# Last layer of a graph network: the mask is added by VectorE instead of TensorE

### What does this kernel compute?

```python
m = embs @ map_w.T + map_b
sem = m.reshape(b, s, h, dk).transpose(0, 2, 1, 3)            # 8 heads of 32
norm = jnp.maximum(jnp.linalg.norm(sem, axis=-1, keepdims=True), COS_EPS)
n = sem / norm
cos = jnp.einsum('bhsd,bhtd->bhst', n, n) * (~sm)
cos_adj = (cos > THRESHOLD)
scores = jnp.einsum('bhsd,bhtd->bhst', q, k) / jnp.sqrt(dk)
scores = jnp.where(sm, NEG, scores)                            # sm is the adjacency
p_attn = jax.nn.softmax(scores, axis=-1) * keep
adj = cos_adj * p_attn
Ax = jnp.einsum('hbst,hbtd->hbsd', adj_h, sem_h)
out = relu((Ax @ gcn_W.T) / (adj_h.sum(-1, keepdims=True) + 1.0))
x = layernorm(x + out)
```

### What does the change do?

VectorE adds the mask to the scores on their way out of PSUM into SBUF, and the maxima and the exponentials work on that copy. The mask matmuls and the bf16 identity go. GpSimd normalises m, in two operations, and makes the addition and the product of the output's scale around VectorE's reciprocal. The orders change on TensorE (pairs ahead of the transposes of x), ScalarE (k and the copy of gates ahead of m), VectorE (the two copies of gates, the output rows) and GpSimd (masks behind the scale).

```diff
+            def scale_sum(t, s):
+                gated, used = t * 2 + (1 + FULL), t + FREED
+                pool.compute_val(gated)
+                pool.compute_val(used)
+                for b in range(GB):
+                    pool.wait_ge(gate_ready[b][s], gated)
+                pool.wait_ge(scale_ready[s], used)
+                pool.tensor_tensor(rcp[s][:], gate_sum[s][:].rearrange("p b h -> p (b h)"),
+                                   row_sum[s][:].rearrange("p b h -> p (b h)"), ALU.add).then_inc(scale_step[s], 1)
+
+            def scale_kept(t, s):
+                full, used = t + FULL, t + FREED
+                pool.compute_val(full)
+                pool.compute_val(used)
+                pool.wait_ge(rcp_done[s], full)
+                pool.wait_ge(keep_ready[s], full)
+                pool.wait_ge(scaled_ready[s], used)
+                pool.tensor_tensor(total[s][:].rearrange("p (b h) -> p b h", b=GB),
+                                   rcp[s][:].rearrange("p (b h) -> p b h", b=GB),
+                                   keep[s][:].to_broadcast([P, GB, GH]), ALU.mult).then_inc(scale_ready[s], 1)
+
+            def normalised(t, s):
+                full = t + FULL
+                pool.compute_val(full)
+                pool.wait_ge(const_ready, 8)
+                pool.wait_ge(inv_norm_ready[s], full)
+                pool.tensor_scalar(flat["sq"][s], flat["sq"][s], INV_NORM_MAX, 1.0, ALU.min, ALU.mult).then_inc(bounded_ready[s], 1)
+                pool.wait_ge(bounded_ready[s], full)
+                pool.tensor_tensor(flat["m"][s], flat["sq"][s], flat["m"][s], ALU.mult).then_inc(n_ready[s], 1)
...
             def graph_masks(t, s):
-                landed, scaled, added = t * 16 + (ATTN_ITS * 16 + 16), t * 3 + FREED, t * 2 + FREED
+                landed, scaled, added = t * 16 + (ATTN_ITS * 16 + 16), t + FREED, t * 2 + (ATTN_ITS + FREED)
                 for count in (landed, scaled, added):
                     pool.compute_val(count)
-                pool.wait_ge(const_ready, 9)
+                pool.wait_ge(const_ready, 8)
                 pool.wait_ge(mask_loaded[s], landed)
-                pool.wait_ge(scale_step[s], scaled)
+                pool.wait_ge(scale_ready[s], scaled)
 
                 pool.tensor_scalar(keep[s][:], mask_raw[s][:, :, 0:1], -1.0, 1.0, ALU.mult, ALU.add) \
                     .then_inc(keep_ready[s], 1)
-                pool.wait_ge(max_ready[1][s], ATTN_ITS + FREED)
-                pool.wait_ge(g_pair_psum[s], added)
+                pool.wait_ge(const_ready, 8)
+                for p in range(2):
+                    pool.wait_ge(max_ready[p][s], added)
 
                 pool.tensor_scalar(mask_add[s][:], mask_raw[s], -MASKED, 0.0, ALU.mult, ALU.add) \
                     .then_inc(mask_ready[s], 1)
 
             def graph(before, now, nxt):
-                for s, other, summed in ((0, 1, before), (1, 0, now)):
-                    if nxt is not None:
-                        graph_masks(nxt, s)
-                    if now is not None:
-                        output_sum(now, s)
+                for s, other, ending, summed in ((0, 1, now, before), (1, 0, nxt, now)):
+                    if ending is not None:
+                        normalised(ending, other)
                     if summed is not None:
                         norm_rows(ATTN_ITS + summed, other)
+                    if now is not None:
+                        scale_sum(now, s)
+                        scale_kept(now, s)
+                    if nxt is not None:
+                        graph_masks(nxt, s)
+                    if now is not None:
+                        output_sum(now, s)
...
             def graph_pairs(t, s, half):
 
                 if half == 0:
-                    pe.wait_ge(mask_ready[s], ATTN_ITS + t + FULL)
                     emptied = (q_ready[s], ATTN_ITS + t), (k_ready[s], ATTN_ITS + t), (inv_norm_ready[s], t), \
                         (v_ready[s], ATTN_ITS + t)
                 else:
-                    emptied = (gt_ready[0][s], t * 2), (gt_ready[1][s], t * 3), None, None
-                for r in (range(4) if half == 0 else (2, 3, 0, 1)):
-                    if emptied[r] is not None:
-                        pe.wait_ge(emptied[r][0], emptied[r][1] + FULL)
-                    pe.matmul(psum[s][:, r, 0:GB * N].rearrange("p (b j) -> p b j", b=GB), ident_bf[:], mask_add[s][:],
-                              start=True, stop=True)
+                    pe.wait_ge(gt_ready[0][s], t * 2 + FULL)
+                    pe.wait_ge(gt_ready[1][s], t * 3 + FULL)
                 for left, right, base in ((qt, kt, 0), (m_rows, m_rows, GB * N)):
                     if half == 0 and left is m_rows:
                         pe.wait_ge(n_ready[s], t + FULL)
                     for b in range(GB):
                         for r in range(4):
+                            if half == 0 and left is qt and b == 0:
+                                pe.wait_ge(emptied[r][0], emptied[r][1] + FULL)
                             rows, cols = slice(r * DK, (r + 1) * DK), slice(b * N, (b + 1) * N)
                             last = pe.matmul(psum[s][:, r, base + b * N:base + (b + 1) * N], left[s][rows, half, cols],
-                                             right[s][rows, half, cols], start=False, stop=True, skip_group_check=True)
+                                             right[s][rows, half, cols], start=True, stop=True)
                 last.then_inc(g_pair_psum[s], 1)
...
                 for s, other, ending in ((0, 1, now), (1, 0, nxt)):
                     if now is not None:
                         transpose_gates(now, s, 1, 0)
+                    if ending is not None:
+                        graph_pairs(ending, other, 0)
                     if nxt is not None:
                         if not (led and s == 0):
                             graph_transpose_x(nxt, s)
-                    if ending is not None:
-                        graph_pairs(ending, other, 0)
                     if now is not None:
                         transpose_gates(now, s, 1, 1)
                         gated_values(now, s, 0)
...
             def graph_exps(t, s, half, p):
                 act.wait_ge(max_ready[p][s], ATTN_ITS + t * 2 + half + FULL)
-                if half == 0:
-                    act.wait_ge(y_ready[s], ATTN_ITS + t + FREED)
-                else:
-                    for a in range(2):
-                        act.wait_ge(gt_psum[a][s], t * 2 + half + FREED)
                 for q in range(2):
                     for b in range(GB):
                         i, h = q * GB + b, 4 * half + 2 * p + q
-                        last = act.activation(probs[s][:, p, i, :], psum[s][:, 2 * p + q, b * N:(b + 1) * N], ACT.Exp,
+                        last = act.activation(probs[s][:, p, i, :], probs[s][:, p, i, :], ACT.Exp,
                                               bias=neg_max[s][:, p * 4 + i:p * 4 + i + 1],
                                               accum_out=row_sum[s][:, b, h:h + 1])
                     last.then_inc(exp_ready[p][s], 1)
...
                     if nxt is not None:
                         m_square(nxt, s)
+                        graph_k(nxt, s)
+                    if ending is not None:
+                        gt1(ending, other, 0)
+                    if nxt is not None:
                         m_out(nxt, s)
-                    if ending is not None:
-                        gt1(ending, other, 0)
-                    if nxt is not None:
-                        graph_k(nxt, s)
                         inverse_norms(nxt, s)
...
-            def normalised(t, s):
-                dve.wait_ge(inv_norm_ready[s], t + FULL)
-                dve.scalar_tensor_tensor(flat["m"][s], flat["sq"][s], INV_NORM_MAX, flat["m"][s], ALU.min, ALU.mult) \
-                   .then_inc(n_ready[s], 1)
...
             def graph_maxima(t, s, half, p):
                 dve.wait_ge(g_pair_psum[s], t * 2 + half + FULL)
+                dve.wait_ge(mask_ready[s], ATTN_ITS + t + FULL)
+                if half == 0:
+                    dve.wait_ge(y_ready[s], ATTN_ITS + t + FREED)
+                for a in range(2):
+                    dve.wait_ge(gt_psum[a][s], t * 2 + half + FREED)
+                dve.tensor_tensor(probs_all[:, s, p * GF:(p + 1) * GF].rearrange("p (q f) -> p q f", q=2),
+                                  psum[s][:, 2 * p:2 * p + 2, 0:GB * N],
+                                  mask_add[s][:].rearrange("p b j -> p (b j)").unsqueeze(1).to_broadcast([P, 2, GB * N]),
+                                  ALU.add).then_inc(masked_ready[p][s], 1)
+                dve.wait_ge(masked_ready[p][s], ATTN_ITS + t * 2 + half + FULL)
                 dve.wait_ge(exp_ready[p][s], ATTN_ITS + (t * 2 + half) * 2 + FREED)
-                dve.tensor_reduce(neg_max[s][:, p * 4:(p + 1) * 4].rearrange("p (q b) -> p q b", q=2),
```

(68 more changed lines are left out.)

1 line of the change is left out of this document (removed).

### What did one profiled run look like?

The page is one execution under the profiler, slowest core; times in us unless marked ns, Lnnn a source line. Parts: engine busy times, 40 slices in busy tenths (PEclk is TensorE's granted clock), DMA queues, the critical chain, the costliest instruction groups (busy, mean ns, idle before and its releaser), DMA issues. The chain is left out here.

```text
span 2637.9 us, 93390 instructions
## 1 busy us (share of the span) xinstructions
PE 2603.5 (99%) x31916; PEld 2371.5 (90%) x31916; DVE 2083.0 (79%) x6042; ACT 2106.9 (80%) x7749; POOL 1031.6 (39%) x1549
## 2 busy tenths in 40 slices
PE   8999999999999999999999999999999999999997
PEld 8999999999999999999999999888888888888886
DVE  6777787887777777788777777778888888888886
ACT  6777777777777777777777777788888888888886
POOL 3444545454444444554545444412212212222222
PEclk9999999999999999999999999999999999999998
DMA  2222222222222212222122222112122122121121
GB/s 83 67 60 68 59 68 59 68 62 80 63 64 62 68 59 68 59 82 68 61 66 63 64 63 64 59 56 62 50 62 62 50 62 59 53 62 58 54 62 41
DMA packets 231552, 164.70 MB, mean 62 GB/s; under 512 B 79328, under 2 KB 231520, under 8 KB 231520
## 3 DMA queue, kind: packets, MB, share of 16 engines
q1 hardware_dynamic: 231520, 164.31, 21.2%
HBM read 97.14 MB, written 67.11 MB: 62 GB/s over the span
## 5 line engine op out<-in xcount | busy, mean ns | idle before, releaser
L833 ACT ACTIVATE probs_all<-probs_all,neg_max 128x128 f32<-128x128 f32 x1536 | 596.1, 389 | 12.9 <-DVE neg_max L1042 2.4
L383 POOL TENSOR_TENSOR probs_all<-probs_all,rcp 128x512 f32<-128x512 f32 x192 | 199.7, 1040 | 705.8 <-DVE rcp L1048 705.8
L924 ACT ACTIVATE probs_all<-psum,neg_max 128x128 f32<-128x128 f32 x1024 | 366.6, 393 | 60.4 <-DVE neg_max L1155 60.4
L1056 DVE COPY probs_t_all<-psum 128x512 f32<-128x512 f32 x192 | 132.9, 692 | 258.9 <-PE psum L521 258.7
L407 POOL TENSOR_SCALAR x_new<-y_sum,neg_mean,rstd 128x256 f32<-128x256 f32 x512 | 282.6, 559 | 137.4 <-ACT rstd L856 127.0
L489 PE MATMUL psum<-xt_hi,w_hi 128*128 128x256 f32 x1536 | 331.3, 297 | 2.1 <-DVE xt_lo L1027 2.1
L847 ACT ACTIVATE ot_hi<-psum 128x512 fp32r<-128x512 f32 x192 | 114.8, 598 | 263.8 <-PE psum L583 263.8
L489 PE MATMUL psum<-xt_hi,w_lo 128*128 128x256 f32 x1536 | 309.3, 283 | 0.0
L489 PE MATMUL psum<-xt_lo,w_hi 128*128 128x256 f32 x1536 | 308.7, 283 | 0.0
L1165 DVE SCALAR_TENSOR_TENSOR probs_all<-psum,probs_all 128x128 f32<-128x128 f32 x1024 | 246.7, 288 | 71.3 <-ACT probs_all L924 71.2
L833 ACT ACTIVATION_READ_ACCUMULATOR probs_all<-probs_all,neg_max 128x1 f32 x1536 | 287.5, 187 | 0.0
(11 more groups left out here) (115 smaller groups left out, 7197.1 us busy)
## 6 DMA issues: line engine op xcount, KB each, us to landing
x_mid<-x_new SPq DMA_DIRECT2D x192, 256.0 KB, 2.1
stage<-x_mid SPq DMA_DIRECT2D x192, 256.0 KB, 2.7
stage<-in_x SPq DMA_DIRECT2D x64, 256.0 KB, 2.7
x_keep<-x_mid SPq DMA_DIRECT2D x64, 256.0 KB, 3.0
out<-x_new SPq DMA_DIRECT2D x64, 256.0 KB, 2.1
mask_words<-in_adj SPq DMA_DIRECT2D x256, 32.0 KB, 2.3
raw_w<-in_attn_w SPq DMA_DIRECT2D x2, 1024.0 KB, 6.4
raw_w<-in_attn_w SPq DMA_DIRECT2D x2, 512.0 KB, 4.3
```

Of the source, the lines that this page charges most:

```text
L383: pool.tensor_tensor(probs[s][:, 0], probs[s][:, 0], rcp[s][:, 0:H].unsqueeze(2).to_broadcast([P, H, N]), ALU.mult).then_inc(probs_ready[0 ...
L833: last = act.activation(probs[s][:, b, h, :], probs[s][:, b, h, :], ACT.Exp, bias=neg_max[s][:, b * H + h:b * H + h + 1], accum_out=row_su ...
L924: last = act.activation(probs[s][:, p, i, :], psum[s][:, 2 * p + q, b * N:(b + 1) * N], ACT.Exp, bias=neg_max[s][:, p * 4 + i:p * 4 + i + ...
```

### How fast was the old version?

| | |
|---|---|
| median of 3 runs | 2639.55 us (2638.81 to 2641.72) |
| the profiled execution's own time | 2639.69 us |
| its span | 2637.9 us |
| TensorE busy over the span | 2603.5 us (99%) |
| VectorE | 2083.0 us (79%) |
| ScalarE | 2106.9 us (80%) |
| GpSimd | 1031.6 us (39%) |
| granted TensorE clock, mean | 0.996 of full speed |
| first and last mask matmul of the last layer | 1717.8 us, 2618.9 us |

### What was expected?

TensorE bounds the stage before, 14.21 us. After, VectorE's 13.3 us of work plus 1.05 us idle give 14.3 to 14.35 us, adding 3 to 8 us over 64 stages: 2643 us, range 2612 to 2665.

### What happened to the run time?

New time over old: 1.0182, so slower.

The kernel with the change takes 2687.59 us (median of 4 runs, 2686.62 to 2687.91) against 2640.02 us before (median of 4 runs, 2638.81 to 2641.72, the three of the table above and one more). The ratio is 1.0182, with a 95% interval of 1.017 to 1.0194: slower by 47.6 us. The forecast was 2643 us with a range of 2612 to 2665.

A forecast was written before the change was run, and what follows sets the result against it.

The forecast's parts named there:

- TensorE bounds the stage before, at 298.9 of 300 us busy.: Last layer before the change: TensorE, busy 298.9 of 300 us, was taken to set the stage of 14.21 us.
- TensorE is relieved by 1.06 us a stage, and alone it would allow 13.15 us.: Two groups of mask matmuls, 0.53 us each, leave TensorE; alone it would allow 13.15 us a stage, 68 us less in all.
- VectorE's work comes to 13.3 us a stage.: VectorE gains four additions, 2.75 us, and loses normalising m, 0.68 us, and about 0.35 us of small operations: 13.3 us.
- VectorE is idle for 1.05 us a stage.: Waits in VectorE's new order were put at 1.05 us a stage, giving stages of 14.3 to 14.35 us.
- the three waits that the forecast reckoned: VectorE idle about 0.15 us before the second half's copy, 0.55 before the first half's copy, 0.35 before the second half's pairs.
- 64 times 0.05 to 0.1 us is added.: Over the last layer's 64 stages, a slightly longer stage was said to add 3 to 8 us.
- The first gate comes 1.3 us later after its pairs.: On VectorE each reduction now first waits for an addition, so the first gate comes some 1.3 us later after its pairs.
- GpSimd has room for what it gets.: GpSimd was said to have room for the work it gets; no size was given.
- The strongest way to the other side, orders that hide half of the waits.: New orders hide half of VectorE's waits: stage 13.8 us, kernel 2614 us; chance of faster by over 0.2% was 0.38.

### Why the forecast missed the size

The forecast was 2643 us, all but no change, with 0.42 for slower and 0.38 for faster. The change took 47.6 us more (ratio 1.0182, 1.017 to 1.0194) and lengthened each of the 64 stages of the last layer from 14.18 to 14.86 us. **The main cause is the four additions of the mask that VectorE makes on the way out of PSUM**: the changed kernel without any mask takes 2618.1 us, so they cost 69.5 us in it, more than the 44.0 us that the mask matmuls cost in the same orders. With the old orders kept, the move of the mask alone took 2714.5 us, 75.3 us more than before.

The new orders and GpSimd's part have no price of their own. With the mask left on TensorE they cost 22.9 us (2662.1 us); with the mask on VectorE they give 26.9 us back.

The additions cost what they do by their place. A loop through two engines sets the stage: VectorE from the pairs (scores and cosines) of the heads' second half to xt_lo (the low part of the transposed activations, which TensorE's next projections need), then TensorE from the projection of m to the next such pairs. Three of the additions lie on VectorE's stretch. Dropping the fourth, behind xt_lo, changed nothing (2687.5 us); dropping the third, right ahead of xt_lo, saved 18.2 us (2669.4 us).

Point by point:

- *TensorE bounds the stage before, at 298.9 of 300 us busy.* Half right. The loop through both engines was all but as long as the stage: TensorE took up its projection 0.24 us behind the end of xt_lo, against 0.14 us after the change, where it waits for it, so only some 0.10 us was free. The busy share did not tell the two apart: it stayed at 298.9 us in the kernel without mask, whose stage was 0.40 us shorter. The Trainium skill, Perfetto Trace Analysis, Identifying the Most-Contended Engine, says that matmul busy time is a poor measure of how near TensorE is to its limit, and names its share of peak throughput and the busy share of the weight loads instead. The trace agrees on the matmul time, by these two stages; the weight loads read 250.2 of 300 us before and 248.2 in the kernel without mask.
- *TensorE is relieved by 1.06 us a stage, and alone it would allow 13.15 us.* The first is right, the second was mis-sized by 0.63 us: the rest of the change spent most of the relief. With the mask gone from both engines the stage is 13.78 us. The forecast gave the new orders no price on TensorE, and with the mask left on TensorE they and GpSimd's part cost 22.9 us.
- *VectorE's work comes to 13.3 us a stage.* Measured 261.54 / 300 x 14.86 = 12.96 us. Each addition takes 0.685 us, as priced by the nearest row, but right behind another operation it starts 0.60 us after it (xt_lo at 2108.39, the addition at 2108.98), and such overlap counts once. Right, and somewhat too high.
- *VectorE is idle for 1.05 us a stage.* **This is the step that failed.** It is idle for 14.86 - 12.96 = 1.90 us, 0.85 us a stage more. Less the work that was priced too high, that is the miss: a stage of 14.86 us and not of at most 14.35, 33 us in 64 stages. Of the three waits that the forecast reckoned by following VectorE's order, two came about as sized: 0.14 us ahead of the copy of the second half's gates (0.15 forecast) and 0.61 us ahead of the copy of the first half's (0.55). The third, ahead of the first addition behind the second half's pairs, is 0.52 or 0.78 us in turn (0.35). The remaining 0.5 us had no term in it: gaps of 0.03 to 0.15 us between each addition and the reduction that needs it, ahead of the statistics and ahead of the output rows. The sum followed VectorE's order alone and never added up the loop: VectorE's 8.00 us from the pairs to xt_lo with three additions, and TensorE's 6.88 us back to the pairs, with no time free at either hand-over, make a stage of 14.88 us. VectorE's wait for the pairs is what this leaves.
- *64 times 0.05 to 0.1 us is added.* The forecast's own numbers, 14.3 to 14.35 against 14.21 us, differ by 0.09 to 0.14 us, so 6 to 9 us. The slip is small beside the miss.
- *The first gate comes 1.3 us later after its pairs.* It comes 2.65 us after the first addition (2101.13 to 2103.78), where it came 1.57 us after the reduction (2110.63 to 2112.20): 1.08 us later, since VectorE's second addition and reduction now fill the 0.28 us in which it waited for the exponentials.
- *GpSimd has room for what it gets.* Right. It is busy 135 of 300 us, and no engine waits for its normalised m in the steady stages. With the normalising put back on VectorE the kernel took 2707.7 us, 20.1 us more than the change.
- *The strongest way to the other side, orders that hide half of the waits.* It did not come: the idle time was 1.90 us and not about 0.5. The orders and GpSimd's part together gave back 26.9 us of the 75.3, and the normalising of m by itself is worth 20.1 us in the new orders.

What stays open: how the cost splits between the two additions of the second half, which were not dropped one by one; which of the reordered calls costs most of the 22.9 us; and how much of the 75.3 us is the loop, since with the old orders VectorE's own order was as long as the loop (its first addition followed its own work without a wait for the pairs).

### What carries over to other kernels?

Before work is moved off the busiest engine, look for the loop that goes through both engines, and for the free time at each of its hand-overs. Where there is next to none, an operation put on the loop can cost up to its full length, and the relief may be worth little (here 0.40 of 1.06 us a stage, with changed orders). Here 0.69 us ahead of the result that the other engine waits for (xt_lo) cost 18 us in 64 stages, not the full 44, because without it TensorE's own chain of matmuls was nearly as long; behind that result the same operation cost nothing. The lengths of the stretches alone tell nothing, since they always add up to the stage. A TensorE that reads 99.6% busy can contain waits; compare the distance between the starts of the same matmul groups (here 32 matmuls in 1.10, 1.26 or 1.41 us, all read as busy).

### What did the runs show of the hardware?

An exponential of 128x128 with its sum starts 0.34 us after the one before it when it reads PSUM, and 0.38 or 0.39 us when it reads SBUF; both write SBUF. First the kernel before, then the kernel after, ScalarE's timeline:

```profile
2103.54 0.38 ACT L924 ACTIVATE probs_all<-psum,neg_max 128x128 f32<-128x128 f32 x1
...
2103.88 0.39 ACT L924 ACTIVATE probs_all<-psum,neg_max 128x128 f32<-128x128 f32 x1
```

```profile
2102.98 0.39 ACT L951 ACTIVATE probs_all<-probs_all,neg_max 128x128 f32<-128x128 f32 x1
...
2103.36 0.39 ACT L951 ACTIVATE probs_all<-probs_all,neg_max 128x128 f32<-128x128 f32 x1
```

With 16 of them a stage the move to SBUF adds some 0.8 us to ScalarE (an estimate, 16 times 0.05 us). It did not set the stage: ScalarE was busy 267 of 300 us, and no piece of it stands in the chain of the two stages that were followed.

GpSimd's bound of the norms (a minimum and a product by 1.0, 128x512) takes 1.92 us, longer than its product of two tensors of the same size, 1.27 us. VectorE was not slowed by the first of these: the addition at 2102.46 ran within it (2101.67 to 2103.59) and took 0.68 us. The Trainium skill, SBUF — State Buffer, Summary: rules for kernel authors, says that VectorE and GpSimd block each other where VectorE runs in a two-port mode, or has two SBUF inputs while GpSimd reads SBUF. The addition has one input in PSUM and one in SBUF, and the trace agrees: it took its usual time.
